# A linear-attention pass: one ScalarE copy goes ahead of a silu, one VectorE residual add ahead of a convolution tap

## What was changed

In `chain_act`, the copy of X of level 5 is issued before the silu of the value rows instead of after it. In `chain_dve`, the first residual half is added before the first convolution tap of the next pass instead of after it. No instruction is added or removed, and no wait changes.

```diff
             f.one_plus()
             copy_x(4)
             tail.square(1)
+            copy_x(5)
             f.silu(2)
-            copy_x(5)
             f.log_sum()
             f.log_decay()
             f.q_square()
@@
             f.a_row()
             tail.scale()
             f.column()
+            tail.residual(0)
             first_tap()
-            tail.residual(0)
             tail.residual(1)
```

## What the kernel has to compute

```python
q = _conv_silu(x @ Wq, conv_q); k = _conv_silu(x @ Wk, conv_k); v = _conv_silu(x @ Wv, conv_v)   # 4 taps
g = -exp(A_log) * log1p(exp(clip(x @ Wfa @ Wfb + dt_bias, -20, 20)))
beta = sigmoid(x @ Wb); qf = l2norm(q) * DH ** -0.5; kf = l2norm(k)
def step(state, (q_i, k_i, v_i, g_i, b_i)):
    state = state * exp(g_i)[..., None]
    inner = einsum('bhk,bhkv->bhv', k_i, state)
    state = state + einsum('bhk,bhv->bhkv', b_i * k_i, v_i - inner)
    return state, einsum('bhk,bhkv->bhv', q_i, state)
o = o * rsqrt(mean(o * o) + EPS) * norm_w * sigmoid(x @ Wga @ Wgb)
x = x + o @ Wo
```

## The kernel as it stood

| what | value |
|---|---|
| time, median of 3 runs | 6084.16 us (6082.53 to 6097.18) |
| profiled execution, span | 6071.5 us |
| busy: TensorE / VectorE / ScalarE / GpSimd | 89% / 56% / 45% / 37% |
| level copies of X (L2182, 192 of them) | 2168.7 to 4155.7 us |
| one pass, from one `rows(1)` on VectorE to the next | 3163.60 to 3225.87 us |
| GpSimd waits for the decays, 31 passes | 334.1 us |
| ScalarE waits for the convolution before the value rows' silu, 31 passes | 116.2 us |
| TensorE waits for the residual ahead of `gate`, 30 passes | 46.0 us |

### Profiler output for the unedited kernel

The page is one execution under the profiler, slowest core; times in us unless marked ns, Lnnn a source line. Parts: engine busy times, 40 slices in busy tenths (PEclk is TensorE's granted clock), DMA queues, the critical chain, the costliest instruction groups (busy, mean ns, idle before and its releaser), DMA issues. The chain is left out here.

```text
span 6071.5 us, 124589 instructions
## 1 busy us (share of the span) xinstructions
PE 5377.8 (89%) x52876; PEld 3575.9 (59%) x52876; DVE 3374.1 (56%) x4652; ACT 2730.4 (45%) x5041; POOL 2237.4 (37%) x1391
## 2 busy tenths in 40 slices
PE   6888699855899689999999999998999988889999
PEld 5777466544666366767667676764444466554444
DVE  5665444444444278888888888885222166662221
ACT  3223344354444366666666656664111166661111
POOL 4554100001000067777777777774222200002222
PEclk8999799977899799999999999999999998889999
DMA  0000100000000000000000000001111100011111
GB/s 28 2 3 2 34 1 1 17 0 34 1 1 1 17 24 19 24 19 18 24 19 24 19 18 25 18 24 76 46 39 39 42 0 0 0 59 59 40 39 45
DMA packets 60472, 136.76 MB, mean 23 GB/s; under 512 B 11622, under 2 KB 23910, under 8 KB 58698
## 3 DMA queue, kind: packets, MB, share of 16 engines
q1 hardware_dynamic: 59978, 129.56, 6.4%
HBM read 127.03 MB, written 2.50 MB: 21 GB/s over the span
## 5 line engine op out<-in xcount | busy, mean ns | idle before, releaser
L607 PE MATMUL ps<-moe_xn_all,moe_w 128*128 128x512 f32 x1792 | 808.3, 594 | 1.7 <-DVE moe_h L720 1.7
L720 DVE TENSOR_TENSOR moe_h<-moe_silu,ps 128x512 f32<-128x512 f32 x224 | 153.8, 687 | 935.8 <-ACT moe_silu L662 928.7
L607 PEld LDWEIGHTS ps<-moe_xn_all,moe_w 128*128 128x128 f32 x1792 | 340.1, 191 | 424.5 <-issue 421.7
L1803 DVE SCALAR_TENSOR_TENSOR kda_cv<-kda_pre,kda_w_front,kda_cv 128x1024 f32<-128x1024 f32 x298 | 586.4, 1968 | 4.2 <-ACT kda_cv L1723 1.7
L662 ACT ACTIVATE moe_silu<-ps 128x512 f32<-128x512 f32 x224 | 133.8, 597 | 985.9 <-PE ps L607 985.9
L563 POOL TENSOR_TENSOR moe_h<-moe_h,moe_cb 128x512 f32<-128x512 f32 x176 | 233.9, 1329 | 696.1 <-DVE moe_h L720 696.1
L2006 POOL TENSOR_TENSOR kda_g<-kda_g,kda_f 128x512 f32<-128x512 f32 x225 | 478.8, 2128 | 15.0
L617 PE MATMUL ps<-moe_h,moe_w 128*128 128x512 f32 x896 | 420.4, 592 | 0.0
L1685 PE MATMUL ps<-kda_xn_all,kda_w_front 128*128 128x512 f32 x808 | 373.0, 605 | 27.0 <-DMA kda_w_front<-in_Kw 24.7
L2035 POOL TENSOR_TENSOR kda_cols<-kda_col,kda_g 128x512 f32<-128x512 f32 x192 | 381.7, 1988 | 17.1 <-POOL kda_f L2012 1.7
L2103 PE MATMUL ps<-kda_x_sb,kda_t 64*64 64x32 f32 x5120 | 310.1, 220 | 41.3 <-ACT kda_x_sb L2182 41.3
(11 more groups left out here) (503 smaller groups left out, 12326.2 us busy)
## 6 DMA issues: line engine op xcount, KB each, us to landing
kda_col<-kda_beta SPq DMA_DIRECT2D x34, 512.0 KB, 4.2
moe_w<-in_Mw SPq DMA_DIRECT2D x6, 2816.0 KB, 20.1
moe_cb<-kda_beta SPq DMA_DIRECT2D x64, 256.0 KB, 3.1
kda_w_front<-in_Kw SPq DMA_DIRECT2D x34, 455.0 KB, 4.3
moe_cb<-kda_beta SPq DMA_DIRECT2D x32, 224.0 KB, 3.0
kda_w_out<-in_Kw SPq DMA_DIRECT2D x32, 192.5 KB, 2.4
moe_cb<-kda_beta SPq DMA_DIRECT2D x32, 192.0 KB, 2.8
moe_cb<-kda_beta SPq DMA_DIRECT2D x32, 160.0 KB, 2.6
```

The source lines that it names most:

```text
L607: last = nc.tensor.matmul(ps_gu[u % 2][r], w13[:, k, i, r], n.xn[:, k, cols(c)], start=k == 0, stop=k == KD - 1)
L1803: ins = nc.vector.scalar_tensor_tensor(cv[i % 2][:], pre[i % 2][:, :, j:j + SEQ], w_vec(w, K_CONV + i * CONV + j), cv[i % 2][:], ALU.mult, ...
```

## Timing with the edit

The kernel now needs 0.82% more time.

The changed kernel takes 6137.99 us (median of 4 runs, 6131.08 to 6147.94) against 6083.34 us before in the same series: a ratio of 1.0082, 95% interval 1.0065 to 1.0099. The medians lie 55 us apart. The forecast was 6076 us, 8 us faster.

What follows compares the result with a forecast made beforehand. The prediction took ScalarE to bound each of the 32 KDA passes near its end. Of 0.57 us saved per pass, about 0.27 stays, 8.6 us in all, giving likeliest 6076 us, range 6063 to 6087 us.

Steps and rivals of the forecast that it cites:

- The copy moved ahead saves 0.57 us per pass, 18 us: On ScalarE near a pass's end: the level 5 copy falls into the wait before the silu, alone saving 18 us.
- Residual half first brings a new wait of 0.5 us, and 0.27 of the 0.57 us stay: On VectorE at a pass's end: waiting for the first output half leaves 0.27 us per pass, 8.6 us in 32.
- GpSimd would release the rows at 3225.26, before VectorE gets to them at 3225.6, so the only cost is the wait: At the next pass's first rows: VectorE arrives at about 3225.6, after GpSimd's release at 3225.26; before, rows started at 3225.87.
- TensorE's earlier gate work counted as nothing: At the next pass's start: gate matmuls begin over 1.5 us earlier, counted as no gain because VectorE is busy without gap.
- The way to the other side: Ahead of GpSimd: another wait eats ScalarE's saving, rows start 0.3 us later per pass, 10 us, 6094 us; slower chance 0.08.

## Afterwards

### Why the prediction was wrong

**The main cause of the loss** is who comes first at the start of a pass. VectorE's first scaled rows and GpSimd's first column scaling slow each other down when they overlap, and the one that starts second pays. Before the change VectorE was first by 0.04 us; with the first residual half ahead of the tap it comes 0.20 us after GpSimd, and its rows take 2.40 us in place of 1.23. TensorE's first product of a pass waits for VectorE, so the start of a pass comes later by it. With the residual half moved alone the kernel took 6148.1 us, 59 us more than before; with the copy moved alone 6068.2 us, 21 less. When GpSimd was held by one added wait until VectorE's second residual half was done, with both halves of the change in place, the kernel took 6074.6 us, not 6138. When VectorE was delayed in the unchanged kernel by one instruction of 0.15 us, so that GpSimd came first by 0.02 us, it lost 66 us.

That fits the Trainium skill, "SBUF — State Buffer", section "Who interferes with whom": a VectorE instruction with two SBUF inputs contends with a GpSimd instruction that reads SBUF, and "Issue order, not op shape, decides who blocks." The trace agrees: in the changed kernel GpSimd's scaling ran from 3264.63 to 3266.14, and VectorE's rows, begun at 3264.83, ended at 3267.23, 1.09 us after it, where they take 1.23 us when they start first.

**The second cause** hangs on the first: TensorE's granted clock. The table has, from the profile of each kernel, the time of a pass, from the start of one diagonal copy on VectorE (L2283, once per pass) to the next. It leaves the first pass out, which leaves 30. The half clock (1.2 GHz) came at two places only: at the start of a pass, behind TensorE's idle gap before its first product, and some 40 us later, behind the silu of the values. "Gap filled" means that TensorE repeats the decay projection in that gap; "held" is the added wait on GpSimd; "delayed" the added instruction on VectorE.

| kernel | quickest pass, us | mean, us | passes at full clock | half clock at the start | half clock behind the silu |
|---|---|---|---|---|---|
| before | 62.3 | 62.8 | 18 | 0 | 12 |
| copy alone | 61.8 | 62.1 | 24 | 0 | 6 |
| both halves | 63.0 | 64.6 | 3 | 27 | 7 |
| both, gap filled | 63.0 | 64.0 | 14 | 7 | 16 |
| both, GpSimd held | 62.0 | 62.6 | 20 | 10 | 5 |
| both, held and filled | 62.0 | 62.4 | 22 | 0 | 8 |
| residual alone | 64.8 | 64.9 | 0 | 30 | 0 |
| before, VectorE delayed | 64.7 | 64.8 | 0 | 0 | 30 |

Where a kernel has passes at full clock, they all lie within 0.4 us of its quickest, and every pass with a stretch at half clock takes some 1.2 us more than the quickest, or longer. From the quickest: the copy gives 0.5 us; the residual half with GpSimd held costs 0.2 of it (62.0 against 61.8); GpSimd's head start costs 1.0 (63.0 against 62.0). What the mean lies above the quickest is the clock: before rounding 0.56 us before and 1.67 with both halves, so 1.1 more. Together -0.5 + 0.2 + 1.0 + 1.1 = 1.8 us per pass, 58 us in 32; the medians lie 55 apart. With GpSimd held the mean lies 0.61 above the quickest, hardly more than before. So nearly all of the clock's 1.1 us came with the head start too: the stretched rows lengthened TensorE's gap from some 2.3 us to 3.5, and the half clock behind it came in 27 passes in place of 10. With VectorE delayed in the unchanged kernel, passes took 64.7 to 64.9 us, 1.2 us more than the 63.5 to 63.7 of passes with a stretch at half clock before; the rest of its 66 us is that now all 30 passes have one, not 12. The Trainium skill, "TensorE: Matmul & The Clock Gate", section "What's actually happening", says that the clock is gated by how busy TensorE has been; here it stood idle for 3.49 us, and behind that the granted clock was 0.50.

Step by step:

- **The copy moved ahead saves 0.57 us per pass, 18 us: right in kind, and near in size in part by luck.** Alone it gave 21 us. In a pass at full clock it saved 0.5 us, 15 us in 32; the rest came of fewer passes with a stretch at half clock, 6 against 12, which was not forecast.
- **Residual half first brings a new wait of 0.5 us, and 0.27 of the 0.57 us stay: right as far as it went.** The wait was 0.43 us, and with GpSimd held the quickest pass is 0.3 us shorter than before.
- **GpSimd would release the rows at 3225.26, before VectorE gets to them at 3225.6, so the only cost is the wait: the step that failed.** I compared the two arrival times, found VectorE 0.34 us behind, and took the rest for slack. The same event also releases GpSimd's own next instruction, so that slack was a head start for a rival. The row that told it was in view before the change: a GpSimd scaling of 2.55 us directly beside VectorE's rows of 1.23, where the same operation takes 1.27 later in the pass. The term left out measured 1.0 us per pass in the stretched rows, and about as much again by the clock.
- **TensorE's earlier gate work counted as nothing: wrong together with the head start, near right without it.** It gained no time, as I said, but it joined TensorE's idle times (1.65 us before the gate, 0.19 before the first product) into one, of 2.0 to 2.3 us with GpSimd held. That alone hardly moved the clock's share of a pass (0.61 us against 0.56). With the stretched rows the gap was 3.2 to 3.5 us, and the clock cost 1.1 us more per pass. Filling it with repeated work gave back 23 us.
- **The way to the other side** was named as a saving eaten ahead of GpSimd. No saving was eaten there; the loss came behind it. Its price, rows 0.3 us later in each pass and 10 us in all, was far from the 55 measured.

What stays open: why the granted clock falls in some passes and not in others of the same kernel. In the delayed kernel it fell behind the silu of the values in every pass, where it fell in 12 of 30 before; the delay changes nothing at that place. That the clock fell behind the longer gap is seen in the traces; why a gap of 2.3 us brought it in some passes only is not.

### What to carry to other kernels

When a reordering makes one engine arrive later than an event that also releases another, ask whether the two slow each other down when they overlap, which shows as a duration well above that of the same operation elsewhere. Here a lead of hundredths of a microsecond decided which of them paid, and it should be the one off the critical path. If it is not, hold the other back with a wait; here one wait was worth 63 us (6138.0 to 6074.6). And before taking work from in front of a wait on TensorE as free, add up the idle time that it joins: in the kernel before, with gaps of 1.65 and 0.19 us, the clock never fell at the start of a pass; behind one gap of 2.0 to 2.3 us it fell in 10 of 30 passes, behind one of 3.2 to 3.5 us in 27 of 30, and behind what the fill left of that, 1.5 to 1.8 us, in 7.

### What the runs showed of the hardware

- VectorE rows and GpSimd scaling that start within 0.2 us of each other: 1.23 and 2.55 us with VectorE first by 0.04, 2.40 and 1.51 with GpSimd first by 0.20, 2.57 and 1.52 with GpSimd first by 0.02. From the first start to the last end the pair takes 2.59 to 2.60 us in all three.
- More matmuls can make a kernel faster: repeating the decay projection in each pass took the changed kernel from 6138.0 to 6115.2 us. Passes with the half clock at their start fell from 27 to 7 of 30.
- A change in one place alters how often the clock falls in another: with VectorE delayed at the start of a pass, the half clock some 40 us later in the pass came in 30 of 30 passes, 12 before. With the residual half moved alone it came there in none, and at the start of the pass in all 30.
